# Transposing quantized tokens by DMA in place of TensorE and ScalarE

## The edit

The tokens' tiles in SBUF (`xqt`), the transposes on TensorE, their two PSUM tiles and the copies on ScalarE are gone. SyncE issues 16 transposing DMAs for each chunk, each of 512 tokens x 128 features, straight from `xq_scr` into `xqT`. Those of the next chunk are issued behind the thirteenth weight load of a chunk (chunks 0 to 3) or behind the second (chunks 4 to 6), where the loads of its token tiles stood behind a chunk's last weight load before. They wait until the chunk before the current one is done with its buffer.

```diff
                     def xq_loads(c):
-                        for tl in range(4 * c, 4 * c + 4):
-                            if tl >= 4:
-                                e.wait_ge(s_tr, 2 * (tl - 3))
-                            e.dma_start(out=xqt[tl % 4][:], in_=xq_scr[tl]
-                                        ).then_inc(s_xq[tl % 4], 16)
+                        if c >= 2:
+                            e.wait_ge(s_mm, gidx[("k", c - 1, 0)])
+                        rows = xq_scr[4 * c:4 * c + 4].rearrange("b p f -> (b p) f")
+                        for dt in range(NDT):
+                            e.dma_start_transpose(out=xqT[c % 2][:, dt, :],
+                                                  in_=rows[:, dt * 128:(dt + 1) * 128]
+                                                  ).then_inc(s_xq[c % 2], 16)
...
                             e.dma_start(out=ring[n % 8][:].rearrange("p a b -> p (a b)"),
                                         in_=tern[tl]).then_inc(s_w[n % 8], 16)
-                        if c + 1 < 8:
-                            xq_loads(c + 1)
+                            if c + 1 < 8 and k == (12 if c < 4 else 1):
+                                xq_loads(c + 1)
                         if 1 <= c <= 4:
                             q_store(c - 1)
...
                 @block.tensor
                 def _(t):
-                    def transposes(T):
-                        tl, g = T // 2, T % 2
-                        t.wait_ge(s_xq[tl % 4], 16 * (tl // 4 + 1))
-                        if T >= 2:
-                            t.wait_ge(s_ev, T - 1)
-                        for j in range(8):
-                            tr = t.transpose(ptr[g][:, j * 128:(j + 1) * 128],
-                                             xqt[tl % 4][:, (g * 8 + j) * 128:(g * 8 + j + 1) * 128],
-                                             ident_bf[:])
-                        tr.then_inc(s_tr, 1)
-
...
-                    for T in range(8):
-                        transposes(T)
                     scale_rows(0)
                     for G, g in enumerate(groups):
...
                         if pos == 0:
-                            t.wait_ge(s_ev, 8 * (c + 1))
+                            t.wait_ge(s_xq[c % 2], 16 * NDT * (c // 2 + 1))
...
-                            if pos >= ng - 8:
-                                transposes(8 * (c + 1) + pos - (ng - 8))
 
                 @block.scalar
                 def _(a):
-                    def evac(T):
-                        tl, g = T // 2, T % 2
-                        c = tl // 4
-                        a.wait_ge(s_tr, T + 1)
-                        a.activation(xqT[c % 2][:, g * 8:(g + 1) * 8,
-                                                (tl % 4) * 128:(tl % 4 + 1) * 128],
-                                     ptr[g][:].rearrange("p (a b) -> p a b", b=128),
-                                     AF.Identity).then_inc(s_ev, 1)
-
                     a.activation(sqf[:], sqf[:], AF.Sqrt, scale=SCALE).then_inc(s_f, 1)
-                    for T in range(8):
-                        evac(T)
...
-                        if c + 1 < 8 and pos >= ng - 8:
-                            evac(8 * (c + 1) + pos - (ng - 8))
```

More of the change, by code:

```diff
@@ L636, in phase_kvq @@
         s_w = [sem(f"k_w{i}") for i in range(8)]
[L637 to L640, removed]
+        s_xq = [sem(f"k_xq{i}") for i in range(2)]
+        s_cs, s_mm, s_rp, s_va, s_ad = (sem("k_cs"), sem("k_mm"), sem("k_rp"), sem("k_va"),
+                                        sem("k_ad"))
         s_dg, s_bc, s_tab, s_sc, s_v = (sem("k_dg"), sem("k_bc"), sem("k_tab"), sem("k_sc"),
@@ L647, in phase_kvq @@
             xqT = [sb(f"k_xqT{i}", [128, NDT, 512], BF16, st) for i in range(2)]
-            xqt = [sb(f"k_xqt{i}", [128, D], BF16, st) for i in range(4)]
             csr = sb("k_csr", [128, 1024], F32, st)
@@ L656, in phase_kvq @@
             stokv = sb("k_stokv", [128, 32], F32, st)
-            ptr = [ps(f"k_ptr{i}", [128, 1024], BF16, st) for i in range(2)]
             pbc = ps("k_bc", [128, 512], F32, st)
```

## The program it belongs to

```python
def bitlinear(x, W):
    sw = jnp.mean(jnp.abs(W)) + 1e-05
    Wq = jnp.clip(jnp.round(W / sw), -1.0, 1.0) * sw
    sx = 127.0 / jnp.clip(jnp.max(jnp.abs(x), axis=-1, keepdims=True), 1e-05, None)
    xq = jnp.clip(jnp.round(x * sx), -128.0, 127.0) / sx
    return jnp.einsum('bsd,od->bso', xq, Wq)
q = bitlinear(x, Wq).reshape(b, s, N_HEADS, D_HEAD).transpose(0, 2, 1, 3)
k = bitlinear(x, Wk).reshape(b, s, N_KV, D_HEAD).transpose(0, 2, 1, 3)
v = bitlinear(x, Wv).reshape(b, s, N_KV, D_HEAD).transpose(0, 2, 1, 3)
...
return bitlinear(out, Wo)
```

## Baseline

| what | value |
|---|---|
| time, median of 3 runs | 3229.84 us (3209.5 to 3600.08) |
| time of the profiled execution | 3208.55 us |
| its span, slowest core | 3206.9 us |
| spans of the 8 cores | 3186.6 to 3206.9 us |
| granted TensorE clock, mean of each core | 0.987 to 0.992 |
| busy: PE, DVE, ACT, POOL | 96%, 36%, 32%, 13% |
| projection stage | about 1880 to 2420 us of the span |

### Its profile

The page is one execution under the profiler, slowest core; times in us unless marked ns, Lnnn a source line. Parts: engine busy times, 40 slices in busy tenths (PEclk is TensorE's granted clock), DMA queues, the critical chain, the costliest instruction groups (busy, mean ns, idle before and its releaser), DMA issues. The chain is left out here.

```text
span 3206.9 us, 47261 instructions; the slowest of 8 cores (3186.6 to 3206.9 us)
## 1 busy us (share of the span) xinstructions
PE 3063.9 (96%) x17686; PEld 1557.5 (49%) x18034; DVE 1166.1 (36%) x1739; ACT 1039.3 (32%) x1019; POOL 404.6 (13%) x445
## 2 busy tenths in 40 slices
PE   6999999999999999999999989999886999999998
PEld 3444444444444444444444444444443656666664
DVE  4222222245112236666211124444336644333222
ACT  4101101022112224444211011100224767888880
POOL 0000000011111110000111102222210011110002
PEclk9999999999999999999999989999998999999999
DMA  8876776679998888888899745554632233332226
GB/s 204 166 153 152 156 155 148 150 158 204 206 222 187 192 194 192 186 196 188 200 209 214 156 136 179 189 197 159 241 125 99 79 119 96 97 95 61 66 62 184
DMA packets 133515, 510.89 MB, mean 159 GB/s; under 512 B 15152, under 2 KB 15536, under 8 KB 117936
## 3 DMA queue, kind: packets, MB, share of 16 engines
q1 hardware_dynamic: 90672, 356.84, 34.6%
q0 software_dynamic: 40320, 142.62, 28.5%
q10 hardware_dynamic: 2304, 8.39, 0.8%
HBM read 566.52 MB, written 79.69 MB: 202 GB/s over the span
## 5 line engine op out<-in xcount | busy, mean ns | idle before, releaser
L323 PE MATMUL f_pg<-xnT,f_ring 128*128 128x512 bf16 x2756 | 634.0, 380 | 6.9 <-ACT xnT L385 3.8
L333 PE MATMUL f_pu<-xnT,f_ring 128*128 128x512 bf16 x2761 | 632.5, 379 | 2.9
L1051 ACT ACTIVATE a_pp<-a_psc 128x1024 bf16<-128x1024 f32 x544 | 554.4, 1024 | 153.6 <-PE a_psc L1026 127.0
L323 PEld LDWEIGHTS f_pg<-xnT,f_ring 128*128 128x128 bf16 x2816 | 275.8, 98 | 336.4 <-issue 6.9
L333 PEld LDWEIGHTS f_pu<-xnT,f_ring 128*128 128x128 bf16 x2816 | 275.5, 98 | 332.2 <-issue 0.2
L490 DVE SCALAR_TENSOR_TENSOR hdnT<-f_pu,c_us,f_sg 128x512 bf16<-128x512 f32 x176 | 132.1, 751 | 737.7 <-PE f_pu L333 731.3
L395 ACT ACTIVATE f_sg<-f_pg,c_gs 128x512 bf16<-128x512 f32 x176 | 121.0, 687 | 795.2 <-PE f_pg L323 794.9
L1006 PEld LDWEIGHTS a_pv<-vaug,a_pp 128*128 128x128 bf16 x4352 | 292.7, 99 | 157.6 <-issue 47.6
L1006 PE MATMUL a_pv<-vaug,a_pp 128*128 128x129 bf16 x4352 | 342.9, 222 | 22.9 <-DVE a_pp L1152 17.1
L740 PE MATMUL k_pg<-k_xqT,k_ring 128*128 128x512 bf16 x1497 | 346.0, 386 | 13.2 <-ACT k_xqT L756 10.8
L1026 PE MATMUL a_psc<-a_q,kT 128*128 128x512 bf16 x978 | 305.6, 386 | 15.2 <-DMA a_q<-q_scr 7.0
(11 more groups left out here) (83 smaller groups left out, 1917.3 us busy)
## 6 DMA issues: line engine op xcount, KB each, us to landing
f_ring<-gu_w POOLq DMA_DIRECT2D x176, 512.0 KB, 7.6
f_xw<-at_w SPq DMA_DIRECT2D x80, 1024.0 KB, 7.8
k_ring<-tern SPq DMA_DIRECT2D x128, 512.0 KB, 4.6
f_xw<-x_perm SPq DMA_DIRECT2D x32, 1024.0 KB, 6.5
f_ring<-dn_w POOLq DMA_DIRECT2D x64, 512.0 KB, 9.5
a_ring<-tern SPq DMA_DIRECT2D x64, 512.0 KB, 3.8
tern<-f_xqb SPq DMA_DIRECT2D x40, 512.0 KB, 9.2
f_xT<-xT_own SPq DMA_DIRECT2D x32, 512.0 KB, 8.2
```

The source lines that it names most:

```text
L323: mm = t.matmul(pg[E % 2][:], wt[:, dt, :], xnT[:, dt, tc * 512:(tc + 1) * 512], start=(dt == 0), stop=(dt == NDT - 1))
L333: mm = t.matmul(pu[E % 2][:], wt[:, dt, :], xnT[:, dt, tc * 512:(tc + 1) * 512], start=(dt == 0), stop=(dt == NDT - 1))
L1051: a.activation(pp[n % 4][:], psc[n % 2][:], AF.Exp).then_inc(s_exp, 1)
```

## Timing with the edit

The edit cost 1.6% of the run time.

The kernel became slower: 3265.14 and 3268.27 us after the change against 3209.5, 3212.23 and 3229.84 us before, which is 1.0158 times the time, with a 95% interval from 1.0096 to 1.022. In some executions of these kernels the clock is lowered on one die or on both and the time is longer (3600.08 us before; 3658.84 and 3724.07 us after, which lifts the median of all four to 3463.56 us), so numbers are given from executions without it or, where there was none, from cores of the other die.

What follows compares the result with a forecast made beforehand. TensorE was taken as the limit of the projection stage, some 540 of 3207 us. Saved 74 us against returned 86 us, less perhaps 12, sums near nothing: 3210 us, range 3145 to 3345.

Steps and rivals of the forecast that it cites:

- 74 us saved: Projection stage: 64 transpose packets on TensorE (29 us) and waits for tokens' loads (34.1 us) and ScalarE's copies (10.8 us) go.
- ahead of the first product: Before the first product nothing hides the transposing transfers: about 25 us with the landing.
- chunks 4 to 6: Key weights and all value weights stand behind the transposes: 43 us in place of 38, 15 us lost each, 45 in all.
- 18 us for a chunk's transposes: Weights' queue: sixteen transposing transfers taken at twice the 9 us issue bound of plain loads, with no row for their price.
- strongest way to the slow side: Transposing transfers go at the pace of small pieces, 31 us a chunk: about 100 us more, time 3310 us.
- Returned: 86 us, less perhaps 12: Projection stage: new waits of 25, 16 and 45 us, less perhaps 12 because TensorE no longer slows after old waits.
- chunks 0 to 3: Weights behind the transposes come some 21 us late, five product groups cover 17 us: 4 us lost each, 16 in all.
- The 12 us for the clock: Projection stage: perhaps 12 us gained because TensorE no longer slows after the old waits.
- The rival: Projection stage: transfers in 256-byte pieces are themselves slow; forecast at 31 us a chunk, 3310 us; slower by over 2%: 0.33.

## Afterwards

### Why the prediction was wrong

**The main cause.** The kernel is 1.6% slower because a transposing DMA costs SyncE 1.23 us to issue (median of 128; a plain load of the weights took 0.32 us before, and a plain copy of the same tokens in the same pieces 0.51 us), and the sixteen of a chunk, a batch, stand on the one queue that also issues the weights, ahead of weights that TensorE needs soon. Each batch holds the queue for 20.2 to 21.7 us; TensorE then waits for the weights behind it, 124.0 us in eight waits. With the same DMAs put behind a chunk's last weight load these waits fell to 52.2 us, and the kernel took 3192 and 3205 us in two executions, where the kernel before took 3212 to 3215 us on the same chip. With each DMA cut in half the issue still took 1.24 us and the waits rose to 278.5 us (on core 4). With plain copies of the same bytes at the same place the waits were 58.2 us and the time 3198 us.

**What was right.** The forecast was 3210 us, next to no change, from 74 us saved and 74 us returned. The 74 us saved were 29 us of transposes on TensorE and 45 us of waits. Both are gone from the trace after. The forecast also named the queue that brings the weights as the place where the saving is paid back, the wait ahead of the first product, and that the short chunks 4 to 6 would lose the most. It took 18 us for a chunk's transposes; measured were 20.2 us. But that came out near because twice the plain issue time happens to be near; the forecast thought of small rows, and the runs showed a fixed price of an issue. Its strongest way to the slow side, 31 us a chunk at the pace of the small pieces, did not come; plain copies in such pieces took 11 to 16 us a chunk.

**The step that failed: "Returned: 86 us, less perhaps 12".** That is the sum of the new waits, less a credit because TensorE would no longer slow after the old ones. The mechanism of the waits was right and their size was off. 131 us were returned, in three terms:

| term | forecast | measured |
|---|---|---|
| ahead of the first product | 25 us | 29.5 us (7.0 and 22.5) |
| chunks 0 to 3 | 16 us (4 each) | 41.6 us (9.3 to 11.6 each) |
| chunks 4 to 6 | 45 us (15 each) | 60.0 us (18.1 to 21.7 each) |

The waits were 45 us more than forecast and, as told below, the credit of 12 us did not come: that is how a sum near nothing became 57 us. The chunks 0 to 3 were mis-sized most. The forecast let the weights come 21 us late (18 us for the batch, which it took as twice the time of plain issues without a row for it, and some 3 us more) and had five groups of products, 17 us, to cover it. The trace has 26.1 us from the first transposing issue (1938.73) to the end of the wait (1964.87): 20.2 us of issues, then 5.8 us until the weight issued next lets TensorE go on. What is over 17 us is not covered, so 5 us more in the one term are 5 us more of wait, in each of four chunks. A cover that is nearly used up makes a sum sensitive in this way. In the short chunks the forecast added up the whole length of a chunk from loads and products. The trace shows a shorter way: from the first transposing issue in chunk 4 (2295.78) to the end of the wait (2322.76) are 27.0 us, and the two groups loaded ahead cover 7 us of it.

**The 12 us for the clock.** The forecast credited 12 us because TensorE would no longer slow after the old waits. That loss was there, and it went: in the trace before, the first row below is 16 products behind a wait for tokens, which took 5.30 us where others took 3.62, and over all the old waits such losses come to about 14 us (some 4 of them in the transposes). But the new waits brought it back. The second row is 32 products after the change at full pace; the 32 behind the wait of chunk 4 took 9.58 us, and behind the eight waits the products lost 16 us in all.

```profile
2276.45 5.30 PE L740 MATMUL k_pg<-k_xqT,k_ring 128*128 128x512 bf16 x16
```

```profile
2346.85 7.07 PE L726 MATMUL k_pg<-k_xqT,k_ring 128*128 128x512 bf16 x32
```

The granted clock goes with this: from 2300 us to the end of the stage it was 0.84 on average after the change, where from 2270 us it had been 0.94 before; during the wait in chunk 4 it was 0.58, near the lower of the two levels (0.5, or 1.2 GHz). So the credit was cancelled, and the sum without it, 131 - 45 - 29 = 57 us, is near what the span grew by (56.7 us).

The same account runs through the kernels traced: idle time of TensorE in the stage, its transposes, and what its work lost behind waits against the same work at full pace.

| kernel (core read) | waits | transposes on TensorE | lost behind waits | sum against before | span against before |
|---|---|---|---|---|---|
| before (slowest) | 45 us | 29 us | 14 us | | |
| the change (slowest) | 131.0 us | none | 16 us | +59 us | +56.7 us |
| transposes behind the last weight load (slowest) | 59.5 us | none | 11 us | -17 us | -16.4 us |
| transposes issued by ScalarE (core 4) | 67.2 us | none | 6 us | -15 us | -17.0 us |
| halves (core 4) | 285.3 us | none | 18 us | +215 us | +215 us |
| plain copies, not transposed (slowest) | 65.3 us | none | 14 us | -9 us | -10.5 us |

**Where the rival stands.** The rival was that transfers in 256-byte pieces are slow in themselves. It explains neither the issue time that did not change at half the size, nor the DMA engines that were at a share of 0.52 during a batch. Issued from ScalarE's queue at the same points of the work, the transposes left no wait for weights at all, with weights and transposes on the same DMA engines; but then sixteen issues took 26 to 39 us, the packets came to a share of 1.10 of the DMA engines, and TensorE waited 60.4 us for tokens on core 4 and up to 95.3 us on the other cores of its die. So the transfers do not explain the slowdown, but they bind when weights and transposes run at once. What makes an issue longer beside other traffic stays open.

The Trainium skill, page "Advanced Engine Details and Errata", section "X-Bar Transpose (TRN2)", says that transposing DMAs are as fast as plain ones and expects 350 to 400 GB/s. No run here shows that: a batch of 2 MB in 20.2 us is 104 GB/s, set by the issue and not by the transfer. By the page's rate a batch would be some 6 us (an estimate), which the products loaded ahead in chunks 0 to 3 would have covered; the measurement decides for DMAs of 128 KB.

The Trainium skill, page "DMA: Bandwidth & Descriptors", section "Why a DMA increments its semaphore by 16 and not by 1", has a table on the faster descriptor hardware of a later chip, whose column for previous generations, which it does not name, gives a cost of each transposing instruction on small tiles in the sequencer, 631 cycles against 512 for a copy, without the transfer. That there is a price of an instruction apart from the transfer agrees with the trace; the ratio does not: 1.23 us here against 0.51 us for a plain copy of the same size.

### What to carry to other kernels

When work moves from a compute engine to a DMA, cost the issue as well as the transfer, and count it on the queue that issues: everything behind it in program order is late by the whole batch. Put such a batch behind the loads that are needed first, and size its cover (work already loaded) against the whole delay, from its first issue to the landing of the load behind it. If DMAs have a fixed price of issue, fewer and larger ones should be cheaper: halving them doubled the price of a batch here, and larger ones were not tried.

### What the runs showed of the hardware

- A transposing DMA of 512 x 128 elements (bf16, 128 KB) took SyncE's queue 1.23 us to issue, and one of 256 x 128 took 1.24 us: no part of it that goes with the size was seen. Larger ones were not tried.
- Beside weight loads the same issues took longer: fifteen took 30.3 us and sixteen 26.4 us from ScalarE's queue, and sixteen 30.6 us on SyncE's queue right behind eight weight loads, where sixteen took 20.2 us on SyncE's queue in the change. From ScalarE's queue the median time to landing was 8.5 us in place of 3.4 us, while the median plain load on the other queue still took 0.32 us to issue.
- Plain copies with pieces of 256 bytes brought the DMA engines to a share of 0.79 at 182 GB/s, where transposes of the same bytes had them at 0.52 and 119 GB/s, so that the plain copies kept the engines busier than the transposes did.
